# A deformable convolution with a mixture of experts on one core: window loads with rows outermost, hats multiplied part by part, tents on ScalarE

## The chip, the core and the metric

The kernel runs on one core of a Trainium2 chip. A core has five engines with instruction streams of their own: PE (TensorE, matrix products), DVE (VectorE), ACT (ScalarE), POOL (GpSimd) and SP (SyncE), which here issues most of the transfers. They run in order, each on its own, and meet at semaphores. Sixteen DMA engines move data between the chip's memory and the core's. The metric is the device time of one execution in microseconds, as the median of runs.

## What is computed

The input `x` is four images of 32 x 32 positions with 128 channels, in float32. A layer normalisation over channels, a deformable 3 x 3 convolution with residual, a second normalisation, and a mixture of 8 experts (top 2) with residual follow each other. What matters here is the deformable convolution: each of the 9 taps of each position reads the image at its own shifted place, by bilinear interpolation.

```python
wi = lax.conv_general_dilated(x, w_offset, ...) + b_offset      # 27 channels: 9 dy, 9 dx, 9 masks
mask = sigmoid(m)
py, px = o1 + base_y, o2 + base_x                               # where tap k of a position reads
v00, v01, v10, v11 = gather(y0, x0), gather(y0, x0 + 1), gather(y0 + 1, x0), gather(y0 + 1, x0 + 1)
sampled = (v00*(1-dy)*(1-dx) + v01*(1-dy)*dx + v10*dy*(1-dx) + v11*dy*dx) * mask
out = einsum('bkcp,fck->bfp', sampled, filt)
...
x = x + conv(norm(x));  t = x + moe(norm(x))                    # gelu experts, top 2 of 8
```

## The kernel before

**Bands and windows.** The 128 image rows are cut into 32 bands of 4 rows; a band has 8 tiles of 4 x 4 positions, 128 positions in all. Offsets are small, so every tap of a tile reads inside a window of 10 x 10 positions around it. A scratch tensor `lines` in memory holds the normalised image with gaps of zeros, its columns reordered so that column d of all 8 tiles lies together (index d * 8 + t). `load_windows` (lines 401 to 407) brings the windows of all tiles of a band into `xwin`: 100 partitions, one per window position, each with 8 tiles x 128 channels, 4 KB. It does so in three parts (`WINDOW_PARTS`, line 46): the 3 columns left of the tile, its 4 columns, the 3 columns right of it. Partition w * 10 + r holds column w, row r. `xwin` has two buffers, by the parity of the band; SP issues the three loads of band b once band b - 2 has been sampled (line 402).

**Interpolation as a matrix product.** The bilinear weight of window position (y, x) is the product of two tents, max(0, 1 - |distance|), one in y and one in x, times the mask. Per band b the chain is:

1. POOL, `distances` (line 561): `dist` = offset + a table, 128 x 180 (9 taps, y and x, 10 positions each). Made three bands ahead.
2. DVE, `hats` (line 879), in four links: `tent` = max(-dist, dist) (line 885); `tent` = min(tent - 1, 0) (line 889); `hat` = x tent * mask (line 893); `prod` = y tent times `hat` over all 10 x 10 positions, 128 x 900 (line 899). Made two bands ahead.
3. PE, `transpose_hats` (line 1326): 9 transposes of 128 x 100; ACT, `evacuate_S` (line 701): copies to `S`, 100 x 1152, one band ahead.
4. PE, `sample` (line 1358): per tile `xwin` against `S`, in three groups of 2, 3 and 3 tiles; ACT, `evacuate_samples` (line 727): three copies to `samp`. Group 0 and group 2 share a bank of PSUM.
5. PE, `project` (line 1385): 9 taps against the filter, in the next step; DVE, `residual` (lines 909, 913, 917): adds to `x1`, mean and variance; ACT, `std_band` (line 734): square root, between the copies of group 0 and group 1; DVE, `normalise`; then PE token transpose (line 1395), ACT `evacuate_tokens` (line 739), gating (line 1399), and DVE's routing chain `choose` and `place_rows`, whose places POOL uses to scatter the rows to the experts (line 588).

**Order.** All streams are written out by hand. `band_loop` runs bands 1 to 3 unrolled, bands 4 to 27 as a hardware loop of four per turn, and the last four unrolled. DVE's step mixes the four links of `hats(b + 2)` with the four of `place_rows(b - 3)`, then `residual(b - 1)` with `choose(b - 2)`, then `normalise(b - 1)`. ACT's step is: three copies of `S` for b + 1, tokens of b - 2, sample group 0 of b, square root of b - 1, groups 1 and 2.

**Ahead of the loop** the images are normalised, stored to `lines` and convolved for the offsets. Windows 0 and 1 are loaded between the stores, then SP loads `x_tiles` (2 MB, line 445), the experts' weights (2.5 MB, line 434) and window 2. DVE makes hats 0 and 1, then the offsets of images 2 and 3 with a flag that tells whether any offset is too far (line 1105); every engine branches on that flag into the loop. **After it** 39 blocks of 256 rows run through the experts, and the result is gathered.

Of the kernel before, what the change touches and what calls it, by code (L numbers as in the profile page):

```python
# [28 lines left out]
P = 128  # L29
IMAGES, SIDE = 4, 32  # L30
C = 128
TAPS = 9
# [102 lines left out]
def program(nc, x_rows, x_tiles, w_offset, b_offset, filt, gate_w, gate_b, experts,  # L135
            rel, base, ident, before, table, dest, padding, out):
    with ExitStack() as ctx:
        def sb(name, shape, dt=F32):
            return ctx.enter_context(nc.sbuf_tensor(name, shape, dt))
# [51 lines left out]
        dist = sb("dist", [P, 2, TAPS * HATS])  # L191
        tent = sb("tent", [P, 2, TAPS * HATS])
        hat = sb("hat", [P, 2, TAPS, WIN])
        prod = sb("prod", [P, 2, TAPS, WIN, WIN])
        S = sb("S", [Q, 2, TAPS * P])
        xwin = sb("xwin", [Q, 2, TILES, C])
        samp = sb("samp", [C, 2, TAPS, P])
# [68 lines left out]
        for name in (  # L266
            "settled tables_ready zeroed border_written gap_written padded x_in_half x_in_0 x_in_1 x_in_2 x_in_3 x1_loaded "
            "experts_loaded ident_loaded idle_cleared early_loaded consts_loaded "
            "stats8 std8 rstd8 xn_ready xn_stored_first xn_stored_rest xnT_psum xnT_ready conv_psum conv_ready turned "
            "offs_ready mask_ready near_ready near_psum far_ready dve_stat8 dve_hat dve_stat dve_rstd dve_slow prod_ready "  # L270
            "dist_ready S_psum S_ready "
            "win_even win_odd samp_psum samp_act e_psum x1_ready std1_ready mean1_ready xn2_ready "
            "t_psum xn2T_ready l_psum base_free base_loaded idx_ready gathered gsum_ready g_psum samp_slow "
            "route stashed place_psum place_ready placed_ready slot_f_ready slot_ready payload_ready scat_even scat_odd "
            "exp_in exp_out warmed share_step count_psum early_psum early_step early_ready plan_step pad_ready plan_ready idle_written pads_written "
            "rows_in_0 rows_in_1 rows_in_2 rows_in_3 w_in_0 w_in_1 w_in_2 w_in_3 "
            "rowsT_psum rowsT_ready h_psum h_ready y_psum2 to_ready y_done "
            "sent_0 sent_1 sent_2 sent_3 back_0 back_1 back_2 back_3 scaled res_step res_ready "
            "stored_0 stored_1 stored_2 stored_3"
        ).split():  # L280
            S_[name] = sem(name)
# [89 lines left out]
        def _(sp):  # L371
# [29 lines left out]
            def load_windows(b, par, image, row):  # L401
                at_least(sp, s.samp_psum, 3 * (b - 1))
                lo = image * PITCH + row
                for w0, w1, first in WINDOW_PARTS:
                    sp.dma_start(xwin[w0 * WIN:w1 * WIN, par, :, :],  # L405
                                 lines[bass.ds(lo, WIN), first:first + (w1 - w0) * TILES, :].rearrange(
                                     "r (w t) c -> w r t c", t=TILES)).then_inc((s.win_even, s.win_odd)[par], 16)

            def pad_image():

# [136 lines left out]
        def _(pool):  # L547
# [13 lines left out]
            def distances(b, par):  # L561

                o = offs[:, b, 0:2 * TAPS].rearrange("p (yx k one) -> p k yx one", yx=2, one=1)
                d = dist[:, par, :].rearrange("p (k yx j) -> p k yx j", k=TAPS, yx=2)
                r = rel_sb[:, :].rearrange("p (k yx j) -> p k yx j", k=TAPS, yx=2)
                at_least(pool, s.dve_hat, (b - 2) * 3 + 1)
                nc.gpsimd.tensor_tensor(d, o.broadcast_to([P, TAPS, 2, WIN]), r, ALU.add  # L567
                                        ).then_inc(s.dist_ready, 1)

# [83 lines left out]
        def _(act):  # L653
# [38 lines left out]
            def mask_image(m):  # L692
                act.wait_ge(s.offs_ready, m + 1)
                bands = slice(m * BPI, (m + 1) * BPI)
                nc.scalar.activation(mask[:, bands, :], offs[:, bands, 2 * TAPS:], ACT.Sigmoid).then_inc(s.mask_ready, 1)

            def evacuate_S(b, par, u):
                act.wait_ge(s.S_psum, b * 3 + u + 1)
                at_least(act, s.samp_psum, (b - 1) * 3)
                k, n = sum(UNITS[:u]), UNITS[u]  # L700
                nc.scalar.activation(S[:, par, k * P:(k + n) * P], bank[u][0:Q, 0:n * P], ACT.Copy  # L701
                                     ).then_inc(s.S_ready, 1)
# [8 lines left out]
            for m in range(IMAGES):  # L711
                if m + 1 < IMAGES:
                    evacuate_xnT(m + 1)
                if m + 2 < IMAGES:
                    std_image(m + 2)
                if m + 1 == IMAGES - 1:
                    mask_image(0)
                evacuate_conv(m)

            def sample_view(par, g):  # L720
                t0 = sum(GROUPS[:g])
# [28 lines left out]

            for u in range(3):
                evacuate_S(0, 0, u)
            evacuate_S(1, 1, 0)
            evacuate_S(1, 1, 1)
            for g in range(3):
                evacuate_samples(0, 0, g)
            evacuate_S(1, 1, 2)
            for m in range(1, IMAGES):
                mask_image(m)
            act.wait_ge(s.warmed, 1)  # L760
# [14 lines left out]
            with act.Else():  # L775
                def step(b, par, _):
                    known = isinstance(b, int)
                    more = not known or b + 1 < BANDS
                    if more:
                        evacuate_S(b + 1, 1 - par, 0)  # L780
                        evacuate_S(b + 1, 1 - par, 1)
                        evacuate_S(b + 1, 1 - par, 2)
                    if not known or b >= 2:
                        evacuate_tokens(b - 2, par)
                    evacuate_samples(b, par, 0)
                    if not known or b >= 1:
                        std_band(b - 1, 1 - par)
                    evacuate_samples(b, par, 1)
                    evacuate_samples(b, par, 2)

                band_loop(act, step)
                evacuate_tokens(BANDS - 2, 0)
                evacuate_rows(0, 0)
                std_band(BANDS - 1, 1)
                warm_gelu()
                evacuate_tokens(BANDS - 1, 1)
# [35 lines left out]
        def _(dve):  # L832
# [43 lines left out]
            def tent_view(par):  # L876
                return tent[:, par, :].rearrange("p (k yx j) -> p k yx j", k=TAPS, yx=2)

            def hats(b, par, link):
                if no_band(b):  # L880
                    return

                if link == 0:
                    dve.wait_ge(s.dist_ready, b + 1)
                    nc.vector.scalar_tensor_tensor(tent[:, par, :], dist[:, par, :], -1.0, dist[:, par, :],
                                                   ALU.mult, ALU.max).then_inc(s.dve_hat, 1)
                elif link == 1:
                    dve.wait_ge(s.dve_hat, b * 3 + 1)
                    nc.vector.tensor_scalar(tent[:, par, :], tent[:, par, :], -1.0, 0.0, ALU.add, ALU.min
                                            ).then_inc(s.dve_hat, 1)  # L890
                elif link == 2:
                    dve.wait_ge(s.dve_hat, b * 3 + 2)
                    nc.vector.tensor_tensor(
                        hat[:, par, :, :], tent_view(par)[:, :, 1, :],
                        mask[:, b, :].unsqueeze(2).broadcast_to([P, TAPS, WIN]), ALU.mult).then_inc(s.dve_hat, 1)
                else:
                    dve.wait_ge(s.dve_hat, b * 3 + 3)
                    at_least(dve, s.S_psum, (b - 1) * 3)
                    nc.vector.tensor_tensor(  # L899
                        prod[:, par, :, :, :], tent_view(par)[:, :, 0, :].unsqueeze(2).broadcast_to([P, TAPS, WIN, WIN]),  # L900
                        hat[:, par, :, :].unsqueeze(3).broadcast_to([P, TAPS, WIN, WIN]), ALU.mult
                    ).then_inc(s.prod_ready, 1)

            def residual(b, par, link):
                if no_band(b):
# [377 lines left out]
        def _(pe):  # L1283
# [41 lines left out]

            def transpose_hats(b, par, u):
                if u == 0:
                    pe.wait_ge(s.prod_ready, b + 1)
                at_least(pe, s.S_ready, (b - 1) * 3 + u + 1)
                for i in range(UNITS[u]):  # L1330
                    last = nc.tensor.transpose(  # L1331
                        bank[u][0:Q, i * P:(i + 1) * P],
                        prod[:, par, sum(UNITS[:u]) + i, :, :].rearrange("p x y -> p (x y)"), ident_sb[:, :])
                last.then_inc(s.S_psum, 1)

            transpose_image(0)
# [249 lines left out]
```

## Time and profile before

| | us |
|---|---|
| median of 3 runs | 397.62 |
| lowest and highest | 395.17, 400.77 |
| the profiled execution | 395.55 |
| its span, first to last instruction | 393.6 |

| engine | busy us | share of the span | instructions |
|---|---|---|---|
| PE | 309.1 | 79% | 2441 |
| DVE | 214.1 | 54% | 943 |
| ACT | 166.2 | 42% | 439 |
| POOL | 176.3 | 45% | 251 |

Busy is the time in which an engine executed instructions other than register, branch and semaphore work. PE is 90% busy and more from 10 to 210 us; the band loop lies there, from about 50 us on. From 220 us on the experts' blocks run, with PE at about 70%. The profile's own span of 393.6 us is 1.95 us shorter than the time of that execution.

### The profile page before, as it was taken

The page shows a single profiled execution, that of the slowest core. Times are in us where ns is not written, and L with a number is a line of the kernel's source. Part 1 is how long each engine was busy: PE and PEld are TensorE (multiplying, and loading weights), DVE is VectorE, ACT ScalarE, POOL GpSimd, SP SyncE. Part 2 cuts the span into 40 slices and gives each one's busy share as a digit, 9 for nine tenths or more (in the row PEclk, how much of TensorE's full clock was granted, in tenths as well). Part 3 has the DMA queues.
Part 4 walks back from the last instruction along what each step waited for, and adds up shares of the span by engine and source line. Part 5 has one row for each costly group of instructions (what it writes and reads, how often), then busy time and mean ns, then how long its engine had stood idle before and what let it go on. Part 6 is the DMA issues. An engine that isn't in the chain of part 4 may idle for free.

```text
span 393.6 us, 9489 instructions
## 1 busy us (share of the span) xinstructions
PE 309.1 (79%) x2441; PEld 274.8 (70%) x2441; DVE 214.1 (54%) x943; ACT 166.2 (42%) x439; POOL 176.3 (45%) x251
## 2 busy tenths in 40 slices
PE   6998799999999999999989797578495867576000
PEld 2565799899999999999888676467384757575000
DVE  5977477788788788878787534111011121021176
ACT  2244554554554555555444433233232233233054
POOL 3010223645554565455445555556546564546500
PEclk9999999999999999999999969889879796899555
DMA  8749422222222222222224525577445535542196
GB/s 245 233 170 372 193 77 95 95 98 86 100 95 86 98 93 99 91 99 93 88 100 129 180 74 179 153 219 225 137 168 182 164 123 174 178 137 93 29 346 265
DMA packets 37386, 57.67 MB, mean 147 GB/s; under 512 B 6540, under 2 KB 23567, under 8 KB 37232
## 3 DMA queue, kind: packets, MB, share of 16 engines
q1 hardware_dynamic: 29232, 47.46, 35.7%
q0 software_dynamic: 4544, 8.44, 6.7%
q10 hardware_dynamic: 3584, 1.49, 1.4%
q8 instruction: 9, 0.15, 0.1%
q14 instruction: 17, 0.14, 0.1%
HBM read 30.49 MB, written 14.97 MB: 115 GB/s over the span
## 4 chain that ended last, share of the span: by engine, by line
PE 51%; DMA 14%; issue 12%; DVE 8%; SPq 5%; another core or an unknown queue 5%; ACT 2%; POOL 1%; POOLq 1%; ACTq 0%; DVEq 0%
PE bank L1358 12%; PE bank L1385 10%; PE bank L1439 9%; PE bank L1448 8%; DMA xwin<-lines 7%; PE bank L1331 4%; PE bank L1312 3%; DMA w_blk<-w_all 3%; DMA wide<-result 2%; SPq L405 2%; PE bank L1428 2%; SPq L469 2%; PE bank L1297 1%; DMA wide<-in_x_rows 1%
## 5 line engine op out<-in xcount | busy, mean ns | idle before, releaser
L588 POOL DMA_INDIRECT routed<-payload,slot x64 | 63.1, 986 | 91.9 <-DVE slot L985 74.6
L640 POOL DMA_INDIRECT result<-y,to x78 | 76.9, 985 | 58.7 <-DVE to L995 37.4
L1439 PE MATMUL bank<-rowsT,w_blk 128*128 128x256 f32 x156 | 50.7, 455 | 36.2 <-issue 14.2
L1358 PE MATMUL bank<-S,xwin 100*128 100x144 f32 x512 | 75.6, 292 | 1.9 <-DMA xwin<-lines 1.7
L1385 PE MATMUL bank<-filt_sb,samp 128*128 128x128 f32 x576 | 74.7, 278 | 2.3 <-ACT samp L727 1.4
L1003 DVE TENSOR_TENSOR y<-bank,w_blk 128x256 f32<-128x256 f32 x39 | 16.6, 425 | 109.1 <-PE bank L1448 61.5
L1385 PEld LDWEIGHTS bank<-filt_sb,samp 128*128 128x128 f32 x576 | 69.4, 192 | 5.3 <-issue 2.9
L1358 PEld LDWEIGHTS bank<-S,xwin 100*128 100x128 f32 x512 | 66.3, 190 | 3.2 <-issue 3.2
L1439 PEld LDWEIGHTS bank<-rowsT,w_blk 128*128 128x128 f32 x156 | 31.3, 223 | 43.2 <-issue 32.0
L727 ACT ACTIVATE samp<-bank 128x432 f32<-128x432 f32 (+1 forms) x96 | 43.8, 482 | 30.6 <-PE bank L1358 30.0
L745 ACT ACTIVATE rowsT<-bank 128x256 f32<-128x256 f32 x39 | 15.0, 384 | 92.2 <-PE bank L1428 42.7
L1448 PE MATMUL bank<-w_blk,hid 128*128 128x128 f32 x312 | 47.1, 300 | 2.7 <-ACT hid L803 2.7
L701 ACT ACTIVATE S<-bank 100x512 f32<-100x512 f32 (+1 forms) x96 | 42.1, 495 | 14.2 <-PE bank L1331 10.1
L1448 PEld LDWEIGHTS bank<-w_blk,hid 128*128 128x128 f32 x312 | 44.0, 217 | 3.0 <-ACT hid L803 2.9
L1331 PE MATMUL bank<-ident_sb,prod 128*100 128x128 f32 x288 | 40.5, 276 | 2.3 <-ACT S L701 1.4
L899 DVE TENSOR_TENSOR prod<-tent,hat 128x900 f32<-128x900 f32 x32 | 36.5, 1140 | 0.5
L1331 PEld LDWEIGHTS bank<-ident_sb,prod 128*100 128x100 f32 x288 | 32.7, 128 | 3.2 <-issue 2.0
L803 ACT ACTIVATE hid<-bank,w_blk 128x256 f32<-128x256 f32 x78 | 32.5, 473 | 3.2 <-remote 3.2
L567 POOL TENSOR_TENSOR dist<-offs,rel_sb 128x180 f32<-128x180 f32 x32 | 16.4, 513 | 26.3 <-issue 10.6
L734 ACT ACTIVATE sd<-mv,eps_t 128x1 f32<-128x1 f32 x32 | 9.4, 294 | 32.8 <-DVE mv L917 31.8
L1312 PE MATMUL bank<-xnT,woff_sb 128*32 128x256 f32 x288 | 17.4, 394 | 0.0
L1428 PE MATMUL bank<-ident_sb,rows_in 128*128 128x128 f32 x78 | 17.2, 307 | 0.0
(118 smaller groups left out, 346.5 us busy)
## 6 DMA issues: line engine op xcount, KB each, us to landing
w_blk<-w_all SPq DMA_DIRECT2D x39, 321.0 KB
xwin<-lines SPq DMA_DIRECT2D x64, 120.0 KB
xwin<-lines SPq DMA_DIRECT2D x32, 160.0 KB
rows_in<-routed SPq DMA_DIRECT2D x39, 129.0 KB
wide<-result SPq DMA_DIRECT2D x8, 512.0 KB, 5.5
w_all<-in_experts SPq DMA_DIRECT2D x4, 642.0 KB, 11.3
x<-in_x_tiles SPq DMA_DIRECT2D x1, 2048.0 KB, 11.5
out_tiles<-res SPq DMA_DIRECT2D x8, 256.0 KB, 3.7
```

The costliest lines, as they stand in the source:

```text
L588: nc.gpsimd.indirect_dma_start(routed, bass.IndirectOffsetOnAxis(slot[:, par, c2:c2 + 1], 0), payload[:, par, c2, :], None).then_inc((s.sc ...
L640: nc.gpsimd.indirect_dma_start(result, bass.IndirectOffsetOnAxis(to[:, slot, j:j + 1].bitcast(U32), 0), y[:, slot, j, :], None, bounds_che ...
L701: nc.scalar.activation(S[:, par, k * P:(k + n) * P], bank[u][0:Q, 0:n * P], ACT.Copy).then_inc(s.S_ready, 1)
L727: nc.scalar.activation(sample_view(par, g), bank[5 + (par + g) % 2][:, 0:GROUPS[g] * TAPS * TT].rearrange("c (t k p) -> c t k p", k=TAPS, ...
L803: nc.scalar.activation(hid[:, slot, h, :], hidden_bank(slot)[:, h * BLOCK:(h + 1) * BLOCK], ACT.Gelu, bias=w_blk[:, slot, HID + h:HID + h ...
L899: nc.vector.tensor_tensor(prod[:, par, :, :, :], tent_view(par)[:, :, 0, :].unsqueeze(2).broadcast_to([P, TAPS, WIN, WIN]), hat[:, par, :, ...
L1312: last = nc.tensor.matmul(bank[2 + m % 2][32 * g:32 * g + 32, 0:2 * P], woff_sb[:, k, :], xnT[:, m % 2, row:row + BPI, k % 3:k % 3 + SIDE] ...
L1331: last = nc.tensor.transpose(bank[u][0:Q, i * P:(i + 1) * P], prod[:, par, sum(UNITS[:u]) + i, :, :].rearrange("p x y -> p (x y)"), ident_ ...
L1358: last = nc.tensor.matmul(bank[5 + (par + g) % 2][:, i * TAPS * TT:(i + 1) * TAPS * TT], xwin[:, par, t, :], weights[:, t], start=True, st ...
L1385: last = nc.tensor.matmul(bank[7][:, 0:C], samp[:, par, j, :], filt_sb[:, j, :], start=(j == 0), stop=(j == TAPS - 1))
L1439: last = nc.tensor.matmul(hidden_bank(slot)[:, h * BLOCK:(h + 1) * BLOCK], w_blk[:, slot, h * P:(h + 1) * P], rowsT[:, slot, :], start=Tru ...
L1448: last = nc.tensor.matmul(bank[slot][:, BLOCK + j * C:BLOCK + (j + 1) * C], hid[:, slot, h, j * P:(j + 1) * P], w_blk[:, slot, W_UP + h * ...
```

## The change

Three edits go together. First, in `load_windows` the window's positions are stored row by row within each part: the load's outermost dimension is now the 10 rows, and inside it the 3 or 4 columns. For the middle part the source is then one run of 40 pieces of 4 KB. Second, DVE's product has to write the positions in that order, so it is split into three instructions, one per part, with `prod` laid out as 100 positions per tap. Third, the tents are made by ACT in two instructions, Abs and Relu(1 - t), in place of DVE's two. In the loop they stand between the token copy and the first sample copy, for band b + 3. POOL's `distances` now waits for ACT's Abs of two bands before instead of DVE's first link.

```diff
@@ load_windows
-    lines[bass.ds(lo, WIN), first:first + (w1 - w0) * TILES, :].rearrange("r (w t) c -> w r t c", t=TILES)
+    lines[bass.ds(lo, WIN), first:first + (w1 - w0) * TILES, :].rearrange("r (w t) c -> r w t c", t=TILES)
@@ distances (POOL)
-    at_least(pool, s.dve_hat, (b - 2) * 3 + 1)
+    at_least(pool, s.tent_abs, b - 1)
@@ new on ACT
+    def tents(b, par, link):
+        if link == 0:
+            act.wait_ge(s.dist_ready, b + 1)
+            at_least(act, s.prod_ready, (b - 1) * WINDOW_LOADS)
+            nc.scalar.activation(tent[:, par, :], dist[:, par, :], ACT.Abs).then_inc(s.tent_abs, 1)
+        else:
+            act.wait_ge(s.tent_abs, b + 1)
+            nc.scalar.activation(tent[:, par, :], tent[:, par, :], ACT.Relu, bias=ones[:, :], scale=-1.0
+                                 ).then_inc(s.tent_ready, 1)
@@ ACT, ahead of the loop, after evacuate_conv(2)
+    for link in range(2):
+        for b in range(2):
+            tents(b, b, link)
...
+    tents(2, 0, 0)
     evacuate_S(1, 1, 0)
+    tents(2, 0, 1)
...
     evacuate_S(1, 1, 2)
+    for link in range(2):
+        tents(3, 1, link)
@@ ACT, step of the loop
     evacuate_tokens(b - 2, par)
+    if not known or b + 3 < BANDS:
+        tents(b + 3, 1 - par, 0)
+        tents(b + 3, 1 - par, 1)
     evacuate_samples(b, par, 0)
@@ hats (DVE)
     if link == 0:
-        dve.wait_ge(s.dist_ready, b + 1)
-        nc.vector.scalar_tensor_tensor(tent[:, par, :], dist[:, par, :], -1.0, dist[:, par, :], ALU.mult, ALU.max)
-    elif link == 1:
-        nc.vector.tensor_scalar(tent[:, par, :], tent[:, par, :], -1.0, 0.0, ALU.add, ALU.min)
-    elif link == 2:
+        dve.wait_ge(s.tent_ready, b + 1)
         nc.vector.tensor_tensor(hat[:, par, :, :], tent_view(par)[:, :, 1, :], mask[:, b, :]..., ALU.mult)
-    else:
-        nc.vector.tensor_tensor(
-            prod[:, par, :, :, :], tent_view(par)[:, :, 0, :].unsqueeze(2).broadcast_to([P, TAPS, WIN, WIN]),
-            hat[:, par, :, :].unsqueeze(3).broadcast_to([P, TAPS, WIN, WIN]), ALU.mult)
+        return
+    w0, w1, _ = WINDOW_PARTS[link - 1]
+    nc.vector.tensor_tensor(
+        prod[:, par, :, w0 * WIN:w1 * WIN].rearrange("p k (y x) -> p k y x", y=WIN),
+        tent_view(par)[:, :, 0, :].unsqueeze(3).broadcast_to([P, TAPS, WIN, w1 - w0]),
+        hat[:, par, :, w0:w1].unsqueeze(2).broadcast_to([P, TAPS, WIN, w1 - w0]), ALU.mult)
@@ transpose_hats (PE)
-    pe.wait_ge(s.prod_ready, b + 1)
+    pe.wait_ge(s.prod_ready, b * WINDOW_LOADS + WINDOW_LOADS)
```

How the instructions stand. On ACT, in a step of the unrolled loop (band 2), before: the copies of `S`, the tokens, the samples with the square root between.

```order
L701 ACTIVATE S<-bank 100x512 x2
L701 ACTIVATE S<-bank 100x128
L739 ACTIVATE xn2T<-bank 128x128
L727 ACTIVATE samp<-bank 128x2x9x16
L734 ACTIVATE sd<-mv,eps_t 128x1
```

The same place of ACT now:

```order
L712 ACTIVATE S<-bank 100x512 x2
L712 ACTIVATE S<-bank 100x128
L754 ACTIVATE xn2T<-bank 128x128
L702 ACTIVATE tent<-dist 128x180
L705 ACTIVATE tent<-tent,ones 128x180
L742 ACTIVATE samp<-bank 128x2x9x16
L749 ACTIVATE sd<-mv,eps_t 128x1
```

Abs and Relu (`tent`) have come in ahead of the first sample copy (`samp`), with no table load beside them.

On ACT ahead of the loop, from the mask of image 0 to the first copies of `S`, now (before, the same rows without the two of `tent`, and with the copies of `conv_sb` in one row of four):

```order
L695 ACT_TABLE_LOAD
L695 ACTIVATE mask<-offs 128x72
L687 ACTIVATE conv_sb<-bank 128x128 x2
L702 ACTIVATE tent<-dist 128x180 x2
L705 ACTIVATE tent<-tent,ones 128x180 x2
L687 ACTIVATE conv_sb<-bank 128x128 x2
L712 ACTIVATE S<-bank 100x512 x2
```

The tents of bands 0 and 1 stand behind the copies of image 2's convolution, which DVE's first hat did not wait for before.

On DVE, in a step of the loop, before (`tent`, `hat` and `prod` are the hats of band b + 2, the others the places of band b - 3):

```order
L885 SCALAR_TENSOR_TENSOR tent<-dist 128x180
L969 TENSOR_TENSOR place<-bank,table_sb 128x8
L888 ISA
L889 TENSOR_SCALAR tent<-tent 128x180
L973 TENSOR_TENSOR placed<-chosen,place 128x16
L892 REGISTER_ALU
L893 ISA
L893 TENSOR_TENSOR hat<-tent,mask 128x90
L979 TENSOR_REDUCE slot_f<-placed 128x2
L897 REGISTER_ALU
L899 TENSOR_TENSOR prod<-tent,hat 128x900
```

The same place of DVE now:

```order
L907 TENSOR_TENSOR hat<-tent,mask 128x90
L986 TENSOR_TENSOR place<-bank,table_sb 128x8
L367 REGISTER_ALU
L915 TENSOR_TENSOR prod<-tent,hat 128x9x30
L990 TENSOR_TENSOR placed<-chosen,place 128x16
L915 TENSOR_TENSOR prod<-tent,hat 128x9x40
L996 TENSOR_REDUCE slot_f<-placed 128x2
L915 TENSOR_TENSOR prod<-tent,hat 128x9x30
```

The two tent rows are gone, the hat leads, and the product stands in three parts between the rows of the places.

## Rows read from the trace of the kernel before

**Rows 1.** Stretches: busy us of each engine (instructions), granted clock, DMA share, GB/s.
```profile
38.00:42.00 4.00, 2.63 (x24) 2.40 (x23) 0.00 (x0) 3.74 (x10) 0.00 (x0) 1.00 1.02 415
...
62.00:198.00 136.00, 133.15 (x1137) 127.86 (x1136) 108.97 (x499) 71.56 (x190) 70.45 (x117) 1.00 0.27 94
```

**Rows 2.** Timeline of PE, first sampling matmuls of bands: start, duration, work.
```profile
50.35 0.66 PE L1358 MATMUL bank<-S,xwin 100*128 100x144 f32 x4
...
55.72 0.66 PE L1358 MATMUL bank<-S,xwin 100*128 100x144 f32 x4
...
199.18 0.66 PE L1358 MATMUL bank<-S,xwin 100*128 100x144 f32 x4
206.32 0.66 PE L1358 MATMUL bank<-S,xwin 100*128 100x144 f32 x4
...
217.69 0.66 PE L1358 MATMUL bank<-S,xwin 100*128 100x144 f32 x4
```

**Rows 3.** Timeline, a weight load of the projection: idle before it in brackets.
```profile
81.96 1.19 PEld L1385 LDWEIGHTS bank<-filt_sb,samp 128*128 128x128 f32 x10 [0.27 <-issue]
```

**Rows 4.** Chain of waits, 84 to 100 us: start, duration, what.
```profile
84.96 1.59 PE bank L1358 x12
...
88.55 6.93 DMA xwin<-lines
...
95.60 0.75 PE bank L1358 x4
...
96.47 1.57 PE bank L1358 x12
```

**Rows 5.** DMA in 62 to 198 us: packets, MB, engines' share; issues, count, KB each.
```profile
q1 hardware_dynamic: 2592, 9.66, 20.2%
...
xwin<-lines SPq DMA_DIRECT2D x47, 120.0 KB
xwin<-lines SPq DMA_DIRECT2D x24, 160.0 KB
```

**Rows 6.** Groups by line, 62 to 198 us: busy us, mean ns | idle before, releaser.
```profile
L899 DVE TENSOR_TENSOR prod<-tent,hat 128x900 f32<-128x900 f32 x24 | 27.7, 1155 | 0.3
L701 ACT ACTIVATE S<-bank 100x512 f32<-100x512 f32 x48 | 26.6, 602 | 3.8 <-PE bank L1331 3.8
...
L889 DVE TENSOR_SCALAR tent<-tent 128x180 f32<-128x180 f32 x23 | 9.9, 432 | 0.0
L727 ACT ACTIVATE samp<-bank 128x288 f32<-128x288 f32 x24 | 9.9, 411 | 21.2 <-PE bank L1358 21.2
...
L885 DVE SCALAR_TENSOR_TENSOR tent<-dist 128x180 f32<-128x180 f32 x24 | 8.8, 369 | 0.8 <-issue 0.5
...
L893 DVE TENSOR_TENSOR hat<-tent,mask 128x90 f32<-128x90 f32 x23 | 7.4, 321 | 1.3 <-issue 0.3
...
L734 ACT ACTIVATE sd<-mv,eps_t 128x1 f32<-128x1 f32 x24 | 7.1, 294 | 23.5 <-DVE mv L917 23.5
...
L909 DVE TENSOR_TENSOR x<-x,bank 128x128 f32 x24 | 6.7, 278 | 0.0
L701 ACT ACTIVATE S<-bank 100x128 f32<-100x128 f32 x23 | 6.5, 285 | 7.1 <-PE bank L1331 4.0 <-remote 3.1
```

**Rows 7.** Timeline ahead of the loop, SP's, DVE's and PE's waits.
```profile
25.62 3.56 SPq L445 DMA_DIRECT2D x<-in_x_tiles  x1
...
43.70 0.35 DVE L885 SCALAR_TENSOR_TENSOR tent<-dist 128x180 f32<-128x180 f32 x1 [6.06 <-POOL dist L567]
...
45.99 1.19 PE L1331 MATMUL bank<-ident_sb,prod 128*100 128x128 f32 x9 [0.90 <-DVE prod L899]
...
48.13 1.38 PE L1385 MATMUL bank<-filt_sb,samp 128*128 128x128 f32 x10 [0.95 <-ACT samp L727]
```

**Rows 8.** Timeline, the first product on DVE and the first transposes that read it.
```profile
29.77 1.09 DVE L899 TENSOR_TENSOR prod<-tent,hat 128x900 f32<-128x900 f32 x1
...
32.45 0.65 PE L1331 MATMUL bank<-ident_sb,prod 128*100 128x128 f32 x4
```

More of the change, by code:

```diff
@@ L193, in program @@
         hat = sb("hat", [P, 2, TAPS, WIN])
-        prod = sb("prod", [P, 2, TAPS, WIN, WIN])
+        prod = sb("prod", [P, 2, TAPS, Q])
         S = sb("S", [Q, 2, TAPS * P])
@@ L270, in program @@
             "offs_ready mask_ready near_ready near_psum far_ready dve_stat8 dve_hat dve_stat dve_rstd dve_slow prod_ready "
-            "dist_ready S_psum S_ready "
+            "dist_ready tent_abs tent_ready S_psum S_ready "
             "win_even win_odd samp_psum samp_act e_psum x1_ready std1_ready mean1_ready xn2_ready "
@@ L406, in load_windows @@
                                  lines[bass.ds(lo, WIN), first:first + (w1 - w0) * TILES, :].rearrange(
-                                     "r (w t) c -> w r t c", t=TILES)).then_inc((s.win_even, s.win_odd)[par], 16)
+                                     "r (w t) c -> r w t c", t=TILES)).then_inc((s.win_even, s.win_odd)[par], 16)
             def pad_image():
@@ L718, in _ @@
                 evacuate_conv(m)
+                if m + 1 == IMAGES - 1:
+                    for link in range(2):
+                        for b in range(2):
+                            tents(b, b, link)
             def sample_view(par, g):
@@ L883, in hats @@
                 if link == 0:
-                    dve.wait_ge(s.dist_ready, b + 1)
-                    nc.vector.scalar_tensor_tensor(tent[:, par, :], dist[:, par, :], -1.0, dist[:, par, :],
-                                                   ALU.mult, ALU.max).then_inc(s.dve_hat, 1)
-                elif link == 1:
-                    dve.wait_ge(s.dve_hat, b * 3 + 1)
-                    nc.vector.tensor_scalar(tent[:, par, :], tent[:, par, :], -1.0, 0.0, ALU.add, ALU.min
-                                            ).then_inc(s.dve_hat, 1)
-                elif link == 2:
-                    dve.wait_ge(s.dve_hat, b * 3 + 2)
+                    dve.wait_ge(s.tent_ready, b + 1)
                     nc.vector.tensor_tensor(
@@ L895, in hats @@
                         mask[:, b, :].unsqueeze(2).broadcast_to([P, TAPS, WIN]), ALU.mult).then_inc(s.dve_hat, 1)
-                else:
-                    dve.wait_ge(s.dve_hat, b * 3 + 3)
+                    return
+                if link == 1:
+                    dve.wait_ge(s.dve_hat, b + 1)
                     at_least(dve, s.S_psum, (b - 1) * 3)
-                    nc.vector.tensor_tensor(
-                        prod[:, par, :, :, :], tent_view(par)[:, :, 0, :].unsqueeze(2).broadcast_to([P, TAPS, WIN, WIN]),
-                        hat[:, par, :, :].unsqueeze(3).broadcast_to([P, TAPS, WIN, WIN]), ALU.mult
-                    ).then_inc(s.prod_ready, 1)
+                w0, w1, _ = WINDOW_PARTS[link - 1]
+                nc.vector.tensor_tensor(
+                    prod[:, par, :, w0 * WIN:w1 * WIN].rearrange("p k (y x) -> p k y x", y=WIN),
+                    tent_view(par)[:, :, 0, :].unsqueeze(3).broadcast_to([P, TAPS, WIN, w1 - w0]),
+                    hat[:, par, :, w0:w1].unsqueeze(2).broadcast_to([P, TAPS, WIN, w1 - w0]), ALU.mult
+                ).then_inc(s.prod_ready, 1)
             def residual(b, par, link):
@@ L1332, in transpose_hats @@
                         bank[u][0:Q, i * P:(i + 1) * P],
-                        prod[:, par, sum(UNITS[:u]) + i, :, :].rearrange("p x y -> p (x y)"), ident_sb[:, :])
+                        prod[:, par, sum(UNITS[:u]) + i, :], ident_sb[:, :])
                 last.then_inc(s.S_psum, 1)
```

## The prediction

> **What bounds the kernel now.** I read the table of stretches first. In the band loop, 62 to 198 us, TensorE (PE) is busy 133 of 136 us at the full granted clock, VectorE (DVE) 109, ScalarE (ACT) 72, GpSimd (POOL) 70 [rows 1]. A PE that is 98% busy looks like the bound, but its ends are modelled, so I counted bands instead: the starts of each band's first sampling matmuls (line 1358) in the timeline of PE. Band 2 starts at 50.35 us, band 3 at 55.72, 5.37 us later, with no wait between; band 31 starts at 217.69. The 29 bands between took 167.34 us, 5.77 each [rows 2]. PE's own work is the same in every band, so 29 x 5.37 = 155.7 us is what PE needs, and 11.6 us is waiting that the busy share hides. That is the most that this stage can give.
>
> Who makes PE wait? Two things, by two views. First, the window loads. In the chain of waits, sampling of one band ends at 84.96 + 1.59 = 86.55; the loads into the buffer that this frees are all issued by 88.55 and land 6.93 us later, at 95.48; PE starts the band that uses them at 95.60 and has sampled it at 98.04 [rows 4]. That cycle of one buffer is 98.04 - 86.55 = 11.5 us, and there are two buffers: 5.75 us a band, just the period seen, and more than PE's 5.37. The DMA view of the loop says why it is so long: the queue of SP moves 9.66 MB there, and its packets took 20.2% of 16 engines' time, which is 3.2 engines all the time, for nothing but these windows (120, 160 and 120 KB a band) [rows 5]. With all engines busy the core moved 415 GB/s at 38 to 42 us, 26 GB/s an engine [rows 1]. So the 0.41 MB of a band sit on three or four engines, which they fill: 0.41 MB at 3.2 x 26 GB/s are 4.9 us of 5.37, before any other traffic on them.
>
> Second, DVE. Its addition into x (line 909) never waits for the projection that it reads (0.0 us idle before 24 of them), so DVE arrives late each time, and ACT's square root (line 734) waits 23.5 us for DVE's mean in 24 bands, 0.98 each, with two sample copies queued behind it on ACT [rows 6]. PE then finds the projection's samples late, by 0.27 us at 81.96 [rows 3].
>
> **The change, part by part.**
>
> *Loads with rows outermost.* Three columns of ten rows become ten rows of three columns (the middle part: four of ten become one run of 40). Bytes and the number of issues stay. No row shows such a load; the bounds are: nothing gained, if the order of the dimensions does not decide how many engines a load uses; or 0.41 MB on 16 engines at 26 GB/s, 1.0 us in place of 4.9. I read the old outermost sizes, 3 and 4, and the 3.2 engines of the DMA view as the same number, so I take ten engines: 0.41 MB / (10 x 26 GB/s) = 1.6 us. That shortens the cycle of a buffer by 3.3 us, to 8.2, well under 2 x 5.37, and the window is no wait any more.
>
> The Trainium skill (DMA: Bandwidth & Descriptors, "Why a DMA increments its semaphore by 16 and not by 1") states that a load runs on the largest number of engines up to 16 that divides the slowest dimension of both sides: 3 and 4 before, 10 after. By that rule the transfer is the same 1.6 us (an estimate); the 3.2 engines of before agree with it, and no run yet shows the ten.
>
> *Tents on ACT.* DVE loses two operations per band, 0.37 and 0.43 us [rows 6]. ACT gains two on 128x180. From its copies of 512 and 128 columns (602 and 285 ns) a column costs 0.83 ns and an instruction 0.18 us: 0.33 us for Abs. Relu has a bias vector; the one-column square root with a bias (294 ns) puts 0.11 us on that: 0.44. Together 0.77 us per band. They stand between the token copy and the first sample copy, where ACT waits 21.2 us in 24 bands, 0.88 each, for PE [rows 6]. So they fit, barely; an overrun falls into the 0.98 us wait for the square root, which is queued next. If that cover were gone, the sample copy and the bank that it frees would be late by 0.77 us at worst. The inputs come from POOL's distances, made a step ahead, and the order shows no table load in the loop.
>
> The Trainium skill (ScalarE: Activation LUTs, "Rules for kernel authors") speaks against this: Relu and its like belong on VectorE. Per operation rows 6 agree that nothing is saved, 0.77 on ACT against 0.80 on DVE; by the rule alone the edit is worth nothing, by the rows it moves work from an engine that is late to one that waits.
>
> *Product in three parts.* 900 columns in 1.155 us and 90 in 0.32 [rows 6] give 1.03 ns a column and 0.23 us an instruction: 0.51 + 0.60 + 0.51 = 1.62 us for 270, 360 and 270 columns, 0.46 more. Bounds: nothing more, if the parts overlap each other's fixed time; 0.74 more, if each of the 270 short runs of three or four costs one column besides. DVE's step falls by 0.80 - 0.46 = 0.34 us, and two waits of DVE on itself go. DVE's lateness costs PE some 0.3 a band where no window is late, so this is about enough.
>
> *Loop, sum.* Of 11.6 us I keep 1.77 for the band at 199.18, which the next follows 7.14 us later [rows 2] with no window late, and 0.05 us for each of the other 28, 1.4. Gain 8.4 us.
>
> *Before the loop.* The first tents now come behind ACT's copies of the third image's convolution, and three products end later than one. The first product ends at 30.86 and PE takes it up at 32.45 [rows 8], so 1.6 us hide that; DVE's offsets queued behind are late by some 0.3 us, and the near/far flag with them: I charge 0.3. On the other side PE waits there 0.90 us for the fourth product and 0.95 us for samples [rows 7]. The product's chain starts at 43.70 and loses 0.34 us, say 0.3. And it starts after 6.06 us in which DVE stood still while DMA was full (share 1.02 at 38 to 42 us [rows 1]). SP needed 3.56 us to issue the load of x at 25.62 [rows 7], which I read as queues still full of the first two windows; spread over more engines these end earlier. Between nothing and the other 1.55 us I take half, 0.8. Sum: 0.8 us gained.
>
> Total 9.2 us. The profiled execution took 395.55 us (span 393.6 and 1.95 around it), 2.1 under the median 397.62; I take 9.2 from both: 386.3 for it, 388.4 for the median. The expert blocks and the end are untouched and move up whole.
>
> **The rivals.** (1) *The loads stay as slow*: the order of dimensions does not spread them. For it: no row shows a ten-row load. Against it: 3.2 engines beside sizes 3 and 4. The buffer's cycle stays 11.5 us for two bands, so the loop gives next to nothing, and with the prologue and a band or two some 2 us: 395.5. (2) *Another in-order wait takes the place*: ACT's 0.77 us in 0.88 of idle leaves 0.1 on the mean. If PE waits 0.2 us a band for a bank or for samples, the gain is 9.2 - 29 x 0.2 = 3.4: 394.2. (3) *Slower: the split product.* If a part with its short runs costs DVE as much as the whole did, 1.155 us, its step grows by 3 x 1.155 - 1.155 - 0.80 = 1.5 us. Its step now is about as long as the band, since DVE never waits for the projection, so the loop would be 29 x 1.5 = 44 us longer: 441. It decides from parts of 0.65 us on (then DVE's step is what it was), and is over 2% slower from 0.75. Against it: 1.03 ns a column leaves little room for such a cost.
>
> **How the numbers follow.** Forecast 0.66, rival 1 0.10, rival 2 0.18, rival 3 0.06. The forecast's own range: loop 6.5 to 11.6, prologue -0.5 to 2, so 384 to 391.6. The range 382 to 395.5 takes in rivals 1 and 2 and leaves out rival 3. A measurement of this kernel can tell about 2% from no change, here under 389.7: four fifths of the forecast lie below it, 0.53, and 0.02 of rival 2, so faster 0.55; same 0.39; slower 0.06.
>
> **What would show it.** Right: first sampling matmuls 5.37 to 5.45 us apart; windows landing some 3 us sooner after their issue, and no PE wait for one; DVE waiting for the projection before its addition; ACT's wait before the first sample copy near 0.1. Wrong: landing times as before (rival 1); bands of 5.5 or more with an ACT copy releasing PE (rival 2); product parts over 0.65 us (rival 3). A start of band 2 after 50.35 would put the error into the prologue.

## The result and the profile after

The changed kernel takes 388.47 us in the median (384.23 to 394.05, 10 runs) against 395.56 for the kernel before in the same comparison (393.22 to 400.77, 10 runs): ratio 0.978 [0.973, 0.984]. The gain is clear; whether it is over 2% the interval leaves open. The forecast was 388.4. The profiled execution spans 386.6 us, 7.0 less than that of before. Each kernel's profile is one execution: below, a loop is marked * where that execution lay over 1.5% above its kernel's fastest run, and it carries little.

Where the 7.0 us lie is read as before, from the first sampling matmuls of bands 2, 3 and 31 in the timeline of PE (start, duration, work; compare [rows 2]):

```profile
49.81 0.66 PE L1375 MATMUL bank<-S,xwin 100*128 100x144 f32 x4
...
55.18 0.66 PE L1375 MATMUL bank<-S,xwin 100*128 100x144 f32 x4
...
210.71 0.66 PE L1375 MATMUL bank<-S,xwin 100*128 100x144 f32 x4
```

Band 2 starts 0.54 us sooner, the 29 bands take 160.90 us in place of 167.34 (5.55 a band, 6.44 us gained), and from there to the end it is 175.9 us in both. The least distance of two bands is 5.37 us, as before; the band that stalled by 1.77 us stalls by 1.40.

The stretches (busy us of PE, PEld, DVE, ACT, POOL with instructions, granted clock, DMA share, GB/s; [rows 1]):

```profile
38.00:42.00 4.00, 2.01 (x11) 1.76 (x10) 0.00 (x0) 3.78 (x10) 0.00 (x0) 0.74 0.85 302
62.00:198.00 136.00, 134.41 (x1179) 132.02 (x1178) 99.79 (x523) 90.32 (x245) 76.19 (x124) 1.00 0.34 98
```

Work has gone from DVE (109 us before) to ACT (72 before), and DMA engines are busier, 0.34 against 0.27, for about the same rate (98 GB/s, 94 before). The groups by line in 62 to 198 us (busy us, mean ns | idle before, releaser; [rows 6]):

```profile
L1375 PEld LDWEIGHTS bank<-S,xwin 100*128 100x128 f32 x391 | 51.1, 190 | 1.6 <-ACT samp L742 1.6
...
L915 DVE TENSOR_TENSOR prod<-tent,hat 128x270 f32<-128x270 f32 x49 | 25.0, 510 | 0.0
...
L915 DVE TENSOR_TENSOR prod<-tent,hat 128x360 f32<-128x360 f32 x24 | 12.6, 523 | 0.0
L705 ACT ACTIVATE tent<-tent,ones 128x180 f32<-128x180 f32 x24 | 10.7, 445 | 0.8
...
L742 ACT ACTIVATE samp<-bank 128x288 f32<-128x288 f32 x24 | 9.7, 404 | 0.2 <-PE bank L1375 0.2
...
L702 ACT ACTIVATE tent<-dist 128x180 f32<-128x180 f32 x24 | 8.7, 360 | 2.1 <-POOL dist L567 1.9
...
L749 ACT ACTIVATE sd<-mv,eps_t 128x1 f32<-128x1 f32 x25 | 7.4, 295 | 17.4 <-DVE mv L934 16.2 <-issue 0.4
...
L926 DVE TENSOR_TENSOR x<-x,bank 128x128 f32 x23 | 6.4, 280 | 0.1
...
L986 DVE TENSOR_TENSOR place<-bank,table_sb 128x8 f32<-128x8 f32 x25 | 4.1, 166 | 25.5 <-PE bank L1435 21.2 <-remote 2.8 <-issue 1.5
```

ACT's 21.2 us of waiting before the first sample copy are now 0.2: the tents stand there (360 and 445 ns). The square root waits 17.4 us in 25, 0.70 each, where it was 0.98. But Abs waits for POOL's distances, 1.9 us, and PE's sampling waits for the bank that the first sample copy frees, 1.6 us. No group of PE waits for `xwin`. In the DMA view of the same stretch (packets, MB, share of 16 engines; [rows 5]) SP's queue holds its engines longer for the same loads:

```profile
q1 hardware_dynamic: 3178, 10.01, 26.6%
...
xwin<-lines SPq DMA_DIRECT2D x50, 120.0 KB
xwin<-lines SPq DMA_DIRECT2D x25, 160.0 KB
```

The rows that turned out to matter most are DVE's between `place` and the addition into x. One band of the kernel before (timeline of DVE: start, duration, work):

```profile
135.13 0.17 DVE L969 TENSOR_TENSOR place<-bank,table_sb 128x8 f32<-128x8 f32 x1 [1.16 <-PE bank L1418]
135.24 0.42 DVE L889 TENSOR_SCALAR tent<-tent 128x180 f32<-128x180 f32 x1
135.59 0.16 DVE L973 TENSOR_TENSOR placed<-chosen,place 128x16 f32<-128x16 f32 x1
135.81 0.25 DVE L893 TENSOR_TENSOR hat<-tent,mask 128x90 f32<-128x90 f32 x1
135.98 0.16 DVE L979 TENSOR_REDUCE slot_f<-placed 128x2 f32<-128x16 f32 x1
136.10 1.10 DVE L899 TENSOR_TENSOR prod<-tent,hat 128x900 f32<-128x900 f32 x1
137.11 0.16 DVE L985 CAST slot<-slot_f 128x2 uint32<-128x2 f32 x1
137.18 0.28 DVE L909 TENSOR_TENSOR x<-x,bank 128x128 f32 x1
```

and one of the changed kernel:

```profile
136.92 0.17 DVE L986 TENSOR_TENSOR place<-bank,table_sb 128x8 f32<-128x8 f32 x1 [1.57 <-PE bank L1435]
137.03 0.44 DVE L915 TENSOR_TENSOR prod<-tent,hat 128x270 f32<-128x270 f32 x1
137.38 0.17 DVE L990 TENSOR_TENSOR placed<-chosen,place 128x16 f32<-128x16 f32 x1
137.47 0.53 DVE L915 TENSOR_TENSOR prod<-tent,hat 128x360 f32<-128x360 f32 x1
137.91 0.16 DVE L996 TENSOR_REDUCE slot_f<-placed 128x2 f32<-128x16 f32 x1
137.99 0.43 DVE L915 TENSOR_TENSOR prod<-tent,hat 128x270 f32<-128x270 f32 x1
138.34 0.16 DVE L1002 CAST slot<-slot_f 128x2 uint32<-128x2 f32 x1
138.41 0.28 DVE L926 TENSOR_TENSOR x<-x,bank 128x128 f32 x1
```

In both, an operation of the hats stands behind each of the first three small operations on places, and DVE hardly pauses. What has changed is what stands there: a tent, `hat` and the whole product before, three parts of the product after, with `hat` now ahead of `place`. From the start of `place` to the end of `slot` it is 2.14 us here before and 1.58 after; over the loop's bands the means are 2.37 and 1.74. The addition into x, on whose mean ACT's square root and two sample copies wait, comes that much sooner.

### The profile page after: what moved, and what is told of

The parts are those of the page before. It is cut to its first block, busy times and chain, and to the rows that moved or that the text cites. A ratio compares the mean times of both kernels' runs of the same rounds, so it can differ in the third digit from the quotient of the medians.

```text
span 386.6 us, 9505 instructions
## 1 busy us (share of the span) xinstructions
PE 305.3 (79%) x2441; PEld 275.5 (71%) x2441; DVE 197.7 (51%) x943; ACT 187.7 (49%) x503; POOL 179.1 (46%) x251
## 4 chain that ended last, share of the span: by engine, by line
PE 46%; issue 13%; DVE 10%; another core or an unknown queue 10%; DMA 7%; ACT 5%; POOL 4%; SPq 3%; POOLq 1%; DVEq 1%; ACTq 0%
PE bank L1375 10%; PE bank L1402 9%; PE bank L1456 7%; PE bank L1348 6%; PE bank L1465 4%; PE bank L1329 3%; PE bank L1445 3%; DMA w_blk<-w_all 2%; DVE prod L915 2%; DMA wide<-result 2%; PE bank L1435 2%; SPq L469 2%; POOL routed L588 2%; ACT hid L825 2%
## 5 line engine op out<-in xcount | busy, mean ns | idle before, releaser
L742 ACT ACTIVATE samp<-bank 128x432 f32<-128x432 f32 (+1 forms) x96 | 44.6, 482 | 11.0 <-PE bank L1375 9.7
L915 DVE TENSOR_TENSOR prod<-tent,hat 128x270 f32<-128x270 f32 (+1 forms) x96 | 48.6, 515 | 0.1
L1348 PEld LDWEIGHTS bank<-ident_sb,prod 128*100 128x100 f32 x288 | 33.5, 130 | 2.8 <-issue 2.6
L567 POOL TENSOR_TENSOR dist<-offs,rel_sb 128x180 f32<-128x180 f32 x32 | 18.3, 577 | 25.2 <-issue 12.2
L986 DVE TENSOR_TENSOR place<-bank,table_sb 128x8 f32<-128x8 f32 x32 | 5.3, 165 | 27.7 <-PE bank L1435 23.5
L1445 PE MATMUL bank<-ident_sb,rows_in 128*128 128x128 f32 x78 | 17.4, 310 | 1.4 <-DMA rows_in<-routed 1.4
```

The lines of the kernel that those rows point to most:

```text
L742: nc.scalar.activation(sample_view(par, g), bank[5 + (par + g) % 2][:, 0:GROUPS[g] * TAPS * TT].rearrange("c (t k p) -> c t k p", k=TAPS, ...
L915: nc.vector.tensor_tensor(prod[:, par, :, w0 * WIN:w1 * WIN].rearrange("p k (y x) -> p k y x", y=WIN), tent_view(par)[:, :, 0, :].unsqueez ...
L1348: last = nc.tensor.transpose(bank[u][0:Q, i * P:(i + 1) * P], prod[:, par, sum(UNITS[:u]) + i, :], ident_sb[:, :])
L1445: last = nc.tensor.transpose(bank[slot][:, j * P:(j + 1) * P], rows_in[:, slot, j, 0:C], ident_sb[:, :])
```

## The experiments

Every kernel was timed in five rounds beside the kernel before on the same chip. The loop is again from band 2's first sampling matmul to band 31's, divided by 29. One profile each gives the loop: x5, which is the changed kernel again, has 160.39* us where the changed kernel has 160.90, so differences of half a microsecond in a loop say nothing.

| Kernel | loads, rows outermost | tents on ACT | product | us a band | ratio to before |
|---|---|---|---|---|---|
| before | no | no | one | 5.77 | 1 |
| x3 | no | yes | one | 5.76* | 1.000 [0.993, 1.006] |
| x9 | yes | no | one | 5.71 | 0.990 [0.985, 0.994] |
| x10 | no | no | parts, together | 5.86* | 1.000 [0.996, 1.005] |
| x2 | yes | no | parts, together | 5.78 | 1.002 [0.996, 1.008] |
| x1 | no | yes | parts, spread | 5.69 | 0.997 [0.991, 1.003] |
| x11 | yes | yes | one | 5.68 | 0.988 [0.983, 0.993] |
| x12 | yes | yes | parts, together | 5.74 | 0.992 [0.988, 0.996] |
| after | yes | yes | parts, spread | 5.55 | 0.978 [0.973, 0.984] |

"Spread" is the changed kernel's order, a part behind each of the first three operations on places; "together" puts all three into one link of the hats.

**One edit taken back.** x1 turns the loads back to columns outermost, with the product's positions:

```diff
-  "r (w t) c -> r w t c", t=TILES)
+  "r (w t) c -> w r t c", t=TILES)
```

> The changed kernel with only the loads turned back: columns outermost, on three or four engines, the product in three parts in the old order of positions, tents on ACT. Theory L (the cycle of a window's buffer set the band before): the loads again land 7 to 8.5 us after their issue, bands return to 5.65 to 5.75 us, the time to about 394, most of the gain is gone. Theory D (it was DVE's lateness): bands stay at 5.55, time about 389.

x2 leaves loads and parts, and puts the tents back on DVE; these take the first three links of the hats, and the parts share the fourth:

```diff
-  tents(b + 3, 1 - par, 0); tents(b + 3, 1 - par, 1)    # ACT
+  link 0: tent = max(-dist, dist); link 1: tent = min(tent - 1, 0); link 2: hat    # DVE
+  link 3: for w0, w1, _ in WINDOW_PARTS: prod[...] = ...
```

> The changed kernel with only the tents turned back to DVE: loads with rows outermost and the product in three parts stay. Theory L: bands stay near 5.55 us, about 389, or get shorter, since ACT's wait for POOL's distances goes. Theory D: DVE's step is 0.46 us longer than before the change, so bands come to 5.8 to 6.0 us and the time to 395 to 402.

Measured: 394.91 us (391.53 to 398.86) and 396.27 us (394.42 to 399.94) beside 399.32 for before. Taking back either edit gives the gain away, though x2 also loses the spreading of the parts. In x1 the windows land 7.8 us after their first issue, as before. In x2 they land soon, yet bands alternate between 5.4 and mostly 6.2 to 6.4 us. So the loads are not the only limit.

**One or two edits alone.** x3 is the kernel before with only the tents on ACT, the changed kernel's `tents` and its calls, and `hats` with two links:

```diff
-  tent = max(-dist, dist); tent = min(tent - 1, 0)      # DVE, links 0 and 1
+  tents(b + 3, 1 - par, 0); tents(b + 3, 1 - par, 1)    # ACT, ahead of evacuate_samples(b, par, 0)
```

> The kernel before with only the tents moved to ACT: loads with columns outermost, product in one piece. Theory L: the loads hold the bands at 5.7 us or more, time 394 to 396, no gain. Theory D: DVE's step is 0.80 us shorter, bands fall to 5.45 and the time to about 387.

x9 is the kernel before with only the loads changed, x11 the same with x3's tents:

```diff
-  "r (w t) c -> w r t c", t=TILES)
+  "r (w t) c -> r w t c", t=TILES)
```

> The kernel before with the rows outermost in the loads and nothing else; positions of the window and of the product then stand in different orders, so the samples are weighted wrongly, with the same instructions and shapes. Theory of two limits at about the same period (the buffer's cycle in the loads, and VectorE's step with ScalarE's square root behind it): the loads' waits on TensorE's chain go, but VectorE's step still takes 5.7 us a band, ratio 0.995 to 1.0. Rival, that the loads alone carried the gain and the split product took it back in the kernel with tents on VectorE: ratio 0.98 to 0.985, 5.6 us a band or less.

> The kernel before with rows outermost in the loads and the tents on ScalarE, the product in one piece (with positions in different orders, so the samples are weighted wrongly, with the changed kernel's loads and tents). Both limits lifted without the price of the split: ratio 0.975 to 0.978, at least as fast as the changed kernel, 5.45 to 5.55 us a band. Rival, that the parts help by coming in pieces: slower than the changed kernel, ratio 0.985 or more.

x10 is the kernel before with only the product split:

```diff
-  prod[:, par, :, :, :] = x tent * hat
+  for w0, w1, _ in WINDOW_PARTS:
+      prod[:, par, :, w0:w1, :] = x tent * hat[:, par, :, w0:w1]
```

> The kernel before with the product in three parts and nothing else. It costs VectorE about 0.4 us a band (three parts 1.54 us in the changed kernel, one piece 1.155). Theory of two limits: VectorE's step rises to 5.9 to 6.1 us a band, 4 to 9 us slower. Rival, that VectorE still has slack beside the loads' cycle: ratio within 0.995 to 1.005.

Measured: x3 397.84 us (392.58 to 402.43), x9 395.06 (390.93 to 397.88), x11 394.74 (392.38 to 397.11), x10 400.52 (395.47 to 403.74), the last three beside 398.96 for before. The tents alone gain nothing. x10 missed its 4 to 9 us more and came out as its rival said: beside the old loads, DVE's 0.39 us more a band does not show in the time. The loads alone gain 1%, more than the theory of two limits allowed, but in the loop only 165.5 us against 167.34. In x9 and x11 the window and the product hold the positions in different orders, so the samples are wrong, and with them what the experts get; I read these two by the loop. x11 overthrew what I expected: with both limits lifted and the split's price saved it should have been as fast as the changed kernel, and its loop takes 164.7 us against 160.9. The way the product is split, which I had charged as a cost, had to be part of the gain. In x11 the product stands whole behind `place`, and the next three operations on places follow with nothing between: 1.95 us from `place` to `slot`, not 1.74.

**The parts together.** x12 is the changed kernel with the same three parts in one place:

```diff
-  w0, w1, _ = WINDOW_PARTS[link - 1]
-  prod[part] = x tent * hat[part]                # links 1, 2 and 3
+  for w0, w1, _ in WINDOW_PARTS:                 # all in link 1
+      prod[part] = x tent * hat[part]
```

> The changed kernel with the three parts of the product issued one behind the other, in the place of the first, and none between the later steps of the places chain (place, placed, slot_f, slot on VectorE). Theory that the parts gained by filling the pauses of that chain: from the start of place to the end of slot it takes 2.2 to 2.5 us rather than 1.74, 5.65 us a band or more (5.68 with the product in one piece), ratio 0.985 to 0.995. Rival, that only VectorE's work in sum counts, which is the same here: 5.55 us a band and ratio 0.978 to 0.981.

Measured: 395.1 us (390.21 to 399.04) beside 397.73, ratio 0.992 [0.988, 0.996]. Its bands 2 and 31 and one band's end on DVE (timeline of PE, then of DVE):

```profile
48.17 0.66 PE L1375 MATMUL bank<-S,xwin 100*128 100x144 f32 x4
...
214.68 0.66 PE L1375 MATMUL bank<-S,xwin 100*128 100x144 f32 x4
```

```profile
127.04 1.24 DVE L915 TENSOR_TENSOR prod<-tent,hat 128x270 f32<-128x270 f32 x3
...
128.19 0.17 DVE L990 TENSOR_TENSOR placed<-chosen,place 128x16 f32<-128x16 f32 x1
...
128.49 0.17 DVE L996 TENSOR_REDUCE slot_f<-placed 128x2 f32<-128x16 f32 x1
...
128.78 0.17 DVE L1002 CAST slot<-slot_f 128x2 uint32<-128x2 f32 x1
...
129.02 0.29 DVE L926 TENSOR_TENSOR x<-x,bank 128x128 f32 x1
...
130.12 0.29 ACT L749 ACTIVATE sd<-mv,eps_t 128x1 f32<-128x1 f32 x1 [1.30 <-DVE mv L934]
...
130.32 0.93 ACT L742 ACTIVATE samp<-bank 128x432 f32<-128x432 f32 x2
...
131.31 1.19 PEld L1402 LDWEIGHTS bank<-filt_sb,samp 128*128 128x128 f32 x10 [0.31 <-ACT samp L742]
```

The same work in another order costs 166.51 us for the loop, 5.6 more, nearly all that the changed kernel gains there. So it is the spreading that gains, and not the split: put together, the parts take 5.74 us a band, the whole product (x11) 5.68. Over before, x12's profile gains 0.8 us in the loop and 2.2 ahead of it. The rows show one way in which the order tells. `placed`, `slot_f`, `slot` and the addition follow each other by 0.24 to 0.30 us, though the small ones take 0.17: `slot_f` and `slot` each wait for the operation before. With a part of the product between, they follow as DVE comes free, and the part is hidden in the pause. Together, the mean from `place` to `slot` is 2.26 us, as expected. The rest of the chain stands there too: mean, square root (for which ACT waited 1.30 us), the two sample copies behind it, and PE's projection, which waits 0.31 us for them.

A second way leads from `slot` over POOL: its scatters wait for `slot`, its next distances stand behind them, and ACT's Abs waits for those. The waits in 62 to 198 us (total, times, longest), first x12, then the changed kernel:

```profile
ACT tent L702 <- POOL dist L567: 5.3, 11, 0.7
```

```profile
ACT tent L702 <- POOL dist L567: 1.9, 5, 0.5
```

In x11 it is 4.7 us in 6 times. That the order is worth the 5.6 us is shown; how they divide between the two ways is not, as no run has the parts together and the distances a band further ahead. Nor does the path alone set the band: from x9 to x11 it falls from 2.40 to 1.95 us and the band by 0.03 only (ACT has the tents there besides), from x11 to the changed kernel by 0.21 and the band by 0.13.

**What is left: 5.55 us, not 5.37.** The rows of the changed kernel at the worst bands (timeline of POOL, ACT and PE):

```profile
109.39 0.88 POOL L567 TENSOR_TENSOR dist<-offs,rel_sb 128x180 f32<-128x180 f32 x1
...
110.38 0.35 ACT L702 ACTIVATE tent<-dist 128x180 f32<-128x180 f32 x1 [0.48 <-POOL dist L567]
110.47 2.09 PE L1375 MATMUL bank<-S,xwin 100*128 100x144 f32 x12
...
111.11 0.39 ACT L742 ACTIVATE samp<-bank 128x288 f32<-128x288 f32 x1
111.56 0.79 PEld L1375 LDWEIGHTS bank<-S,xwin 100*128 100x128 f32 x6 [0.32 <-ACT samp L742]
```

The distances come late, Abs with them, then the first sample copy and the third group of samples that needs its bank. Two edits against it: the distances a band further ahead (x4, again as x6), and the tents behind the first sample copy (x7); x8 has both, x5 is the changed kernel again beside them.

```diff
 # POOL's step, x4, x6, x8
-  distances(b + 3, 1 - par)
+  distances(b + 4, par)
 # ACT's step, x7, x8
-  tents(b + 3, ...)
   evacuate_samples(b, par, 0)
+  tents(b + 3, ...)
```

> The changed kernel with POOL's distances made one band earlier (four ahead in place of three). In the changed kernel bands take 5.55 us where PE needs 5.37; ACT waited for POOL's distances in 5 of 24 bands, 0.5 us at most, and PE for ACT's first sample copy in as many. If that wait is what is left, ACT's tents wait for nothing, bands come to 5.42 to 5.45 us and the time falls by 3 us to about 385.5. If ACT's tents are too long for their place in any case, or DVE's late place sets it, bands stay at 5.55.

> The changed kernel itself, beside the three that follow on one chip. Expected: ratio to before near 0.978, 5.55 us a band between the first sampling matmuls of bands 2 and 31; if the ratio comes out above 0.985, the gain of the first comparison was in part that chip's.

> The changed kernel with POOL's distances one band further ahead (band b+4 in step b), so that ScalarE's Abs finds them ready. Theory that Abs waiting for POOL's distances makes the rest of 5.55 against 5.37 us a band: those waits (1.9 us in the loop) are gone and with them TensorE's 1.6 us for the late first sample copy, 2 to 4 us below the changed kernel. Rival, that they are spare time in ScalarE's step (it waits as long for TensorE's banks right behind): within 1 us of the changed kernel.

> The changed kernel with the two tent operations behind the first copy of samples instead of ahead of it. Theory that a first copy held up by the tents stops TensorE's third group of samples (1.6 us of waits in 5): PE's wait on that copy goes, 5.45 us a band or less, 2 to 3 us below the changed kernel. Rival, that the square root behind the tents then comes late, as it did with two copies ahead of it in the kernel before: its wait lands on VectorE's normalisation, and the time is as the changed kernel's or up to 4 us above.

> Both: distances one band further ahead and the tents behind the first copy. If each of the two waits costs by itself, 3 to 6 us below the changed kernel (5.40 us a band, 383 to 386 us); if the loop is by now bound by TensorE's own stream, within 1 us of the better of the two.

Measured: x4 391.0 us (387.41 to 394.52), ratio 0.987 [0.977, 0.996], beside x1 to x3. Beside each other, with 395.91 for before: x5 386.9 us, 0.980 [0.971, 0.989]; x6 385.93, 0.981 [0.972, 0.989]; x7 387.22, 0.982 [0.972, 0.991]; x8 389.14, without an interval. None can be told from the changed kernel, where 2 to 6 us less were expected. The waits did go: in x8 neither Abs nor the sampling waits, and bands 7 to 28 take 5.45 us on the mean against 5.52 in the changed kernel. But the first five from band 2 take 29.4 us against 27.1, and this eats it up (timeline of PE and ACT in x8):

```profile
67.58 1.72 PE L1376 MATMUL bank<-S,xwin 100*128 100x144 f32 x12
...
70.39 0.53 ACT L743 ACTIVATE samp<-bank 128x432 f32<-128x432 f32 x1 [0.96 <-PE bank L1376]
...
70.97 1.19 PEld L1403 LDWEIGHTS bank<-filt_sb,samp 128*128 128x128 f32 x10 [0.80 <-ACT samp L743]
```

Sampling ends at 69.30 by the (modelled) records, and the copy of its last group starts 1.1 us later, where at other bands it starts at once. What holds it there, none of the runs tells. In the changed kernel the longer bands come twice in four (5.37, 5.42, 5.6, 5.75), and a turn of the loop is four bands; whether the turn has a part in it was not tried.

## Why the prediction was right, and where not

**The sum.** Time, sign and stage were right: 388.4 forecast, 388.47 measured, all but 0.5 us of the gain in the loop. That the time agrees to 0.1 us is luck: the gain was 7.1 us and not 9.2, and the kernel before ran at 395.56 in this comparison, not at the 397.62 from which the 9.2 were taken, so two errors of 2.1 us cancel. Of the loop's 8.4 us 6.44 came. The missed part is the term "0.05 us for each of the other 28" bands: it is 0.13 (5.2 us over 155.7, less 1.40 for the stalled band, over 28).

**Loads.** That ten rows spread over ten engines was right. In the loop SP's queue has 235 packets of 4 bytes before and 734 after, 3.3 and 9.8 a load, beside the data in packets of 4 KB; I read them as one for each engine that a load uses. x1, with three and four columns, has 240, and x9, which changes the loads alone, 727. The Trainium skill (DMA: Bandwidth & Descriptors, "Why a DMA increments its semaphore by 16 and not by 1") gives 3, 4 and 10 engines by its divisor rule; these counts agree. The size was off: the forecast had 1.6 us of transfer in place of 4.9. From a band's first packet to its last it is 5.7 us before and 3.2 after (medians of 24 bands), from first issue to last packet 7.9 and 4.9. The three issues of a band take SP 2.0 us in both, so the third part cannot start sooner, and packets are slower (below). It was enough all the same: 3.0 us off a cycle of 11.5 leaves 8.5, under 2 x 5.37, and PE's wait for windows is gone. What the loads are worth depends on the rest: 1.8 us of loop alone (x9), 4.1 with tents and spread parts there (x1 against after).

**Tents on ACT.** Both prices held: 360 and 445 ns against 0.33 and 0.44 us forecast, in the idle time named. "POOL's distances, made a step ahead" failed: they are made in the same step, and Abs waits 1.9 us for them in the loop. That is rival 2, in part: 1.6 us of PE's waits, not 0.2 a band. x6 and x8 took it away without a gain that can be told. The Trainium skill (ScalarE: Activation LUTs, "Rules for kernel authors") has Relu and its like on VectorE; alone the move is worth nothing (x3), which agrees. What it does here is empty two links of DVE's hats, into which the parts of the product go.

**Product in parts.** This is the step that missed its cause. The parts take 510, 523 and 510 ns, 1.54 us against 1.155 before, near the forecast +0.46. But "DVE's step falls by 0.80 - 0.46 = 0.34 us" added up busy time. On the path from `place` to `slot` the fall is 0.63. With the product still whole (x11) it is 0.42: a tent has left the path, and `hat` has moved ahead of `place`. The spread parts then take off 0.21 more, although they cost DVE 0.39 of work, since they lie in pauses of the chain on places. Put together (x12) the same parts lengthen the path to 2.26 and leave 0.8 us of the loop's 6.4. Rival 3, a costly split, fell: no part takes over 0.53 us on the mean.

**Signs.** ACT's wait before the first copy went to nothing and the windows land 3.0 us sooner, as foretold. The bands are not 5.37 to 5.45 us apart: at 5.55, with an ACT copy that releases PE, they show the sign set for rival 2, though the time is the forecast's and not rival 2's 394.2. DVE waiting for the projection did not appear (0.1 us in 23): DVE's slack collects at `place`, 25.5 us in 25 (15.2 in 23 before), where it waits for PE, just ahead of the parts.

**Ahead of the loop**, 0.54 us for 0.8 forecast, but one profile can't carry that: x5, the same kernel, starts band 2 at 48.27. The rows of the changed kernel that answer to [rows 7]:

```profile
25.33 0.59 SPq L445 DMA_DIRECT2D x<-in_x_tiles  x1
...
40.23 2.13 PE L1348 MATMUL bank<-ident_sb,prod 128*100 128x128 f32 x9 [1.99 <-issue]
...
42.02 0.25 DVE L907 TENSOR_TENSOR hat<-tent,mask 128x90 f32<-128x90 f32 x1 [5.04 <-issue]
```

The issue of x takes 0.59 us, not 3.56, and DVE's chain starts 1.68 sooner than at 43.70. The loads do that to the issue: it takes 0.58 to 0.62 us in every run with the new ones, x9 among them, and 3.53 to 3.56 in every run with the old; that full queues were the reason is a reading. Behind 1.99 us without work, PE's nine transposes then took 2.13 us. The granted clock was 0.50 from 39.9 to 43.3 us, the lower of the two levels (1.2 and 2.4 GHz), and 0.74 over 38 to 42. In x5, behind 1.73 us without work, it stayed at 1.00, the transposes took 1.16, and band 2 starts 1.54 us sooner, 2.08 before that of the kernel before. So the 0.54 us are at least in part what a fall of the clock, which x5's profile does not have, left of a larger gain.

## What to carry to other kernels

Where small operations that wait for each other alternate with large ones on an in-order engine, the large ones are partly free: split them and put a piece into each pause, and count the path through the chain, not the busy time. Where two limits lie at nearly the same period (here a buffer's cycle and DVE's chain, 5.7 to 5.8 us), lifting one shows little, and only runs with combinations tell what an edit is worth. Before an edit is charged as the price of another, take it away by itself.

## What the runs showed of the hardware

A load on more engines held them longer for the same bytes: a packet of 4 KB took 186 ns before (185 in x1) and 234 ns after, 22 and 17.5 GB/s an engine, and SP's queue filled 26.6% of 16 engines against 20.2%. Three times the engines shortened a band's transfer by less than half. Why a packet takes longer is not shown. Nothing in the loop noticed; whether the spread costs time where DMA is the limit was not tried.
